# Message passes of a graph network on one core: edges in the order of the adjacency tiles, rows partly gathered and partly picked by TensorE

### Which function is being tuned?

```python
h = x + L0(x, src, dst, edge_weight)          # 3125 nodes, 50000 edges sorted by dst, 64 features
...                                           # L0, L1, L2: three other graph layers, each with a layernorm
def _mpnn_layer(h, efeat, src, dst, W_msg, b_msg, W_app, b_app):      # L3, run twice
    m = relu(concat([h[src], efeat]) @ W_msg + b_msg)                 # 50000 x 64, one row an edge
    agg = segment_sum(m, dst, 3125)
    return relu(concat([h, agg]) @ W_app + b_app) + h
```

### Which lines change?

The message passes no longer use `records_d`, which shrinks to 16 bytes an edge. They take the 728 tiles in pair order, as 91 groups of eight. In a group the first four (every fourth group) or three tiles have their rows gathered by GpSimd. For the others TensorE picks the rows out of the table in SBUF: the source block is fixed within a tile, so a row is a 0/1 matrix (one made by VectorE for the lower 128 nodes, one by ScalarE for the upper) times a slice of the table, two matmuls a tile. The low parts of the sources come from a bfloat16 row in HBM, broadcast to all partitions.

The edges' own terms of both layers are made once, early, in edge order (transposes and matmuls, 98 steps of four tiles), stored to `terms` and scattered by GpSimd in 391 indirect DMAs of 512 bytes an edge into `records_a`, in pair order. That scatter stands between those of `records_p` and `records_d`. `records_a` (47.7 MB) is filled with zeros first, by 26 DMAs. VectorE adds these terms in the passes. Unused slots of `records_p` get sources spread over the nodes in place of 0.

The diff, cut to its core:

```diff
-REC = META + F
+REC = META
...
+TG = 8
+NTG = -(-EC // TG)
+TH = 4
+NTH = -(-EC // TH)
+TR = 3
+MG = 8
+NMG = TP // MG
+MR = 4
+MQ, MREST = NMG // MR, NMG % MR
+LT = -(-TP // P)
+FETCH = [4, 3, 3, 3]
+MPICK = MG - min(FETCH)
...
+        terms = dram("terms", (P * EC, 2 * F))
+        records_a = dram("records_a", (P * TP, 2 * F))
+        low_rows = dram("low_rows", (1, TP * P), BF16)
...
+        def turn_of(l, s):
+            return (MREST * l + s) % MR, MQ * l + (MREST * l + s) // MR
+        def rows_before(l, s):
+            q, _ = turn_of(l, s)
+            before = 2 * ITERS * GRP
+            if l:
+                before += FETCH[q] * len(range(q, NMG, MR))
+            return 16 * (before + FETCH[s % MR] * (s // MR + 1))
+        flat_table = message_table.rearrange("p b d -> p (b d)")
+        halves_of_table = [flat_table[:, h * F:h * F + NB * F] for h in range(2)]
...
+            own_terms = terms.rearrange("(p c) f -> p c f", p=P)
+            def fill_terms(t):
+                sp.dma_start(term_table[:, t:t + AFILL, :],
+                             zeros[:, :].bitcast(FP32).unsqueeze(1).to_broadcast([P, AFILL, 2 * HID])).then_inc(filled_a, 16)
+            sp.wait_ge(zeros_made, 1)
+            def load_own(g):
+                n = min(TG, COLS - g * TG)
+                if g >= TR:
+                    sp.wait_ge(own_turned, min(2 * (g - TR + 1), NTH))
+                sp.dma_start(own_ring[:, g % TR, 0:n, :], own[:, g * TG:g * TG + n, :]).then_inc(own_in[g % TR], 16)
+                if g == NTG - 1:
+                    sp.dma_start(own_ring[0:TAIL, g % TR, n, :], a["edge_attr"][COLS * P:EDGES, :]).then_inc(own_in[g % TR], 16)
+            for g in range(TR):
+                load_own(g)
+            for g in range(NTG):
+                n = min(TG, EC - g * TG)
+                sp.wait_ge(own_copied, min(2 * (g + 1), NTH))
+                sp.dma_start(own_terms[:, g * TG:g * TG + n, :], own_out[:, g % TR, 0:n, :]).then_inc(terms_stored[g % TR], 16)
+                if g + TR < NTG:
+                    load_own(g + TR)
+                if g * AFILL < TP // 2:
+                    fill_terms(g * AFILL)
...
-                    rows_out = tables[n].rearrange("(p b) d -> p b d", p=P)
-                    for k in range(NG):
-                        sp.wait_ge(product_out, PROJ["mpnn1" if g == 2 else "mpnn2"]["index"] * NG + k + 1)
-                        sp.dma_start(rows_out[:, k * GB:(k + 1) * GB, :], t64[:, k * GB:(k + 1) * GB, :])\
-                            .then_inc(table_stored, 16)
-                    with sp.Fori(0, ITERS) as i:
-                        for s in range(RING):
-                            sp.wait_ge(summed, i * RING + (GPP * g + s + 1))
-                            sp.dma_start(attr_ring[:, s, :, :],
+                    def load_group(i, s):
+                        q, _ = turn_of(l, s)
+                        g0 = i * MR + (NMG * l + s + 1)
+                        t0 = i * (MR * MG) + s * MG
+                        sp.wait_ge(picked_lo, g0)
+                        sp.wait_ge(picked_hi, g0)
+                        k = FETCH[s] * P
+                        sp.dma_start(low_ring[:, q, k:], low_rows[:, t0 * P + k:(t0 + MG) * P].to_broadcast([P, MG * P - k]))\
+                            .then_inc(low_in[q], 16)
+                        sp.wait_ge(msg_added, g0)
+                        sp.dma_start(edge_ring[:, q, :, :], tile_terms[:, t0:t0 + MG, :]).then_inc(edge_in[q], 16)
+                    for u in range(NMG):
+                        if u == MR:
+                            rows_out = tables[n].rearrange("(b p) d -> p b d", p=P)
+                            for k in range(NG):
+                                sp.wait_ge(product_out, PROJ["mpnn1" if l == 0 else "mpnn2"]["index"] * NG + k + 1)
+                                sp.dma_start(rows_out[:, k * GB:(k + 1) * GB, :], message_table[:, k * GB:(k + 1) * GB, :])\
+                                    .then_inc(table_stored, 16)
+                        load_group(u // MR, u % MR)
...
+            def load_terms(g):
+                n = min(TG, EC - g * TG)
+                nc.gpsimd.dma_start(term_ring[:, g % TR, 0:n, :], own_terms[:, g * TG:g * TG + n, :]).then_inc(term_in[g % TR], 16)
+            for s in range(TR):
+                pool.wait_ge(terms_stored[s], 16 * len(range(s, NTG, TR)))
+            pool.wait_ge(filled_a, 16 * (TP // 2 // AFILL))
+            load_terms(0)
+            load_terms(1)
+            for g in range(NTG):
+                pool.wait_ge(term_in[g % TR], 16 * (g // TR + 1))
+                for c in range(g * TG, min((g + 1) * TG, EC)):
+                    m = P if c < COLS else TAIL
+                    nc.gpsimd.indirect_dma_start(
+                        out=records_a, out_offset=bass.IndirectOffsetOnAxis(ap=slot_p[0:m, c:c + 1], axis=0),
+                        in_=term_ring[0:m, g % TR, c - g * TG, :], in_offset=None).then_inc(scattered_a[g % TR], 16)
+                if g + 2 < NTG:
+                    if g:
+                        scattered_terms(pool, g - 1)
+                    load_terms(g + 2)
+            scattered_terms(pool, NTG - 1)
...
-                pool.wait_ge(attr_in[h], 16 * (k // 2 + 1) + (16 if k == NQT - 1 else 0))
...
+            for l in range(2):
+                pool.wait_ge(low_copied, 1)
+                pool.wait_ge(table_stored, 16 * NG * (l + 1))
+                for g in range(NMG):
+                    s = g % MR
+                    q, _ = turn_of(l, s)
+                    pool.wait_ge(msg_added, NMG * l + g + 1)
+                    for j in range(FETCH[s]):
+                        t = g * MG + j
+                        nc.gpsimd.indirect_dma_start(
+                            out=row_ring[:, q, j * F:(j + 1) * F], out_offset=None, in_=tables[GATHERS[2 + l]],
+                            in_offset=bass.IndirectOffsetOnAxis(ap=src_at[:, t:t + 1], axis=0)).then_inc(gathered[q], 16)
...
+            def turn_own(u):
+                g, n = u // 2, min(TH, EC - u * TH)
+                if u % 2 == 0:
+                    pe.wait_ge(own_in[g % TR], 16 * (g // TR + 1) + (16 if g == NTG - 1 else 0))
+                if u >= 2:
+                    pe.wait_ge(ownT_out, u - 1)
+                for j in range(n):
+                    k = P if u * TH + j < COLS else TAIL
+                    c = (4 + u % 2) * BANK + j * P
+                    last = nc.tensor.transpose(ps[0:F, c:c + k], own_ring[0:k, g % TR, u % 2 * TH + j, :], ident[0:k, 0:k])
+                last.then_inc(own_turned, 1)
+            turn_own(0)
+            for u in range(NTH):
+                if u + 1 < NTH:
+                    turn_own(u + 1)
+                pe.wait_ge(ownT_out, u + 1)
+                if u >= 2:
+                    pe.wait_ge(own_copied, u - 1)
+                for j in range(min(TH, EC - u * TH)):
+                    k = P if u * TH + j < COLS else TAIL
+                    c = (6 + u % 2) * BANK + j * HID
+                    last = nc.tensor.matmul(ps[0:k, c:c + HID], ownT[:, u % 2, j * P:j * P + k], w_edge[:, :], start=True,
+                                            stop=True, skip_group_check=True)
+                last.then_inc(own_made, 1)
...
-            def turn_attr(l, i, s, first=False):
-                n = NPASS - 2 + l
-                pe.wait_ge(att_loaded[s], i * 16 + 16 * (ITERS * l + 1))
-                if not first:
-                    pe.wait_ge(att_ready, i * RING + (GPP * l + s))
-                pe.sem_inc(pe_steps, 1)
-                for j in range(GRP):
-                    last = nc.tensor.transpose(ps[0:F, ATT0 + j * P:ATT0 + (j + 1) * P], attr_ring[:, s, j, :], ident[:, :])
-                last.then_inc(att_turned, 1)
-            def project_attr(l, i, s, first=False):
-                pe.wait_ge(att_ready, i * RING + (GPP * l + s + 1))
-                if not first:
-                    pe.wait_ge(att_added, i * RING + (GPP * l + s))
-                m0 = MSG0 + BANK * (s % 2)
-                for j in range(GRP):
-                    last = nc.tensor.matmul(ps[:, m0 + j * F:m0 + (j + 1) * F], attrT[:, j * P:(j + 1) * P],
-                                            w_msge[l][:, :], start=True, stop=True, skip_group_check=True)
-                last.then_inc(att_projected, 1)
+            def message_group(l, i, s):
+                q, used = turn_of(l, s)
+                g0 = i * MR + (NMG * l + s + 1)
+                c0 = MSG0 + q * BANK
+                v = offsets(from_at, i, s)
+                pe.wait_ge(msg_added, g0)
+                pe.wait_ge(picked_lo, g0 + MR)
+                pe.wait_ge(picked_hi, g0 + MR)
+                m = FETCH[s % MR]
+                for j in range(m, MG):
+                    for h in range(2):
+                        last = nc.tensor.matmul(ps[:, c0 + j * F:c0 + (j + 1) * F], picks[h][:, q, (j - m) * P:(j - m + 1) * P],
```

(160 more changed lines are left out.)

143 lines of the change are left out of this document (66 added, 77 removed).

### What did one profiled run look like?

One profiled execution on the slowest core, in us unless ns is written; L12 is line 12 of the kernel. 1 busy time (PEld: TensorE's weight loads), 2 busy tenths in 40 slices (PEclk: granted clock), 3 DMA queues, 4 the chain that ended last, 5 costly groups with the idle time before them and its releaser, 6 DMA issues.

```text
span 4682.9 us, 73280 instructions
## 1 busy us (share of the span) xinstructions
PE 3617.4 (77%) x19841; PEld 2882.2 (62%) x19859; DVE 1445.3 (31%) x4804; ACT 1109.8 (24%) x2169; POOL 2439.7 (52%) x2482
## 2 busy tenths in 40 slices
PE   4600069699999989977777656889998999889997
PEld 4600057579478679855554444664556888778886
DVE  8600069670000000154443533431333222132222
ACT  3300027700000000012455575007451111111111
POOL 0777788787200000067774666770004777667774
PEclk8555579999999989955555555559996555555555
DMA  3300014549868888622234333126672222322222
GB/s 144 71 5 2 2 55 173 193 130 318 286 228 272 294 315 284 230 67 53 69 73 90 107 89 75 26 25 215 227 259 47 53 51 53 42 55 53 51 53 36
DMA packets 440793, 570.56 MB, mean 122 GB/s; under 512 B 262635, under 2 KB 288124, under 8 KB 435036
## 3 DMA queue, kind: packets, MB, share of 16 engines
q1 hardware_dynamic: 359804, 472.40, 31.8%
q0 software_dynamic: 79712, 82.19, 9.5%
q10 hardware_dynamic: 1152, 14.48, 0.7%
HBM read 440.99 MB, written 127.84 MB: 121 GB/s over the span
## 4 chain that ended last, share of the span: by engine, by line
POOL 38%; PE 36%; issue 14%; ACT 5%; DVE 4%; DMA 3%; ACTq 1%; POOLq 0%; DVEq 0%; SPq 0%
POOL arena L687 30%; PE ps L821 12%; POOL records_p L645 8%; PE ps L897 6%; PE ps L783 6%; PE ps L845 5%; DMA arena<-adj 1%; ACT arena L1230 1%; PE ps L946 1%; ACT ps L1234 1%; DVE arena L1390 1%; DMA arena<-table,arena 1%; ACT arena L1211 1%; PE ps L1048 1%; ACT arena L1232 1%
## 5 line engine op out<-in xcount | busy, mean ns | idle before, releaser
L687 POOL DMA_INDIRECT arena<-table,arena x1664 | 1581.4, 950 | 998.5 <-issue 501.5
L926 PE MATMUL ps<-arena 128*128 128x64 f32 x3328 | 790.2, 426 | 234.9 <-ACT arena L1270 112.6
L926 PEld LDWEIGHTS ps<-arena 128*128 128x128 f32 x3328 | 733.2, 329 | 319.1 <-issue 308.4
L783 PE MATMUL ps<-arena 128*128 128x256 f32 x1456 | 342.0, 392 | 465.0 <-DVE arena L1581 416.6
L783 PEld LDWEIGHTS ps<-arena 128*128 128x128 f32 x1456 | 277.9, 195 | 530.2 <-issue 493.1
L821 PE MATMUL ps<-arena 128*128 x5000 | 571.4, 278 | 20.2 <-DMA arena<-adj 20.2
L821 PEld LDWEIGHTS ps<-arena 128*128 128x128 f32 x5000 | 569.2, 194 | 23.3 <-DMA arena<-adj 12.8
L666 POOL DMA_INDIRECT records_d<-arena,slot_d x391 | 464.8, 1189 | 121.1 <-issue 118.0
L645 POOL DMA_INDIRECT records_p<-arena,slot_p x391 | 379.3, 970 | 233.9 <-issue 123.0
L676 POOL DMA_DIRECT2D table<-arena x10 | 5.5, 551 | 847.7 <-DVE arena L1714 793.4
L946 PE MATMUL ps<-arena 128*128 128x256 bf16 x728 | 285.1, 392 | 185.3 <-ACT ps L1234 104.6
(11 more groups left out here) (277 smaller groups left out, 3572.7 us busy)
## 6 DMA issues: line engine op xcount, KB each, us to landing
arena<-adj SPq DMA_DIRECT2D x750, 320.0 KB, 3.5
adj<-arena SPq DMA_DIRECT2D x25, 1600.0 KB
arena<-cnt_s SPq DMA_DIRECT2D x50, 800.0 KB, 4.5
arena<-cnt_d SPq DMA_DIRECT2D x50, 800.0 KB, 4.4
arena<-table,arena POOLq DMA_INDIRECT x1664
arena<-records_d SPq DMA_DIRECT2D x104, 256.0 KB, 3.1
records_d<-arena SPq DMA_DIRECT2D x16, 884.0 KB, 13.2
arena<-records_d ACTq DMA_DIRECT2D x8, 1768.0 KB, 9.6
```

Source lines behind the costliest of these rows:

```text
L687: nc.gpsimd.indirect_dma_start(out=msg_ring[:, s, j * F:(j + 1) * F], out_offset=None, in_=tables[n], in_offset=bass.IndirectOffsetOnAxis( ...
L783: last = nc.tensor.matmul(ps[:, bass.ds(cols[j], SB)], to_f[s][:, j, :], from_f[s][:, j, :], start=False, stop=False, skip_group_check=True)
L926: last = nc.tensor.matmul(ps[:, bass.ds(c, d)], sel_ring[:, s, j, :], rhs, start=False, stop=False, skip_group_check=True)
```

### How fast was the old version?

| | before |
|---|---|
| time, median of 3 runs | 4699.85 us (4695.65 to 4704.9) |
| profiled execution: its time, its span | 4684.74 us, 4682.9 us |
| PE busy | 3617.4 us (77%) |
| POOL (GpSimd) busy | 2439.7 us (52%) |
| DVE (VectorE) busy | 1445.3 us (31%) |
| ACT (ScalarE) busy | 1109.8 us (24%) |
| chain that ended last, largest lines | POOL L687 30%, PE L821 12%, POOL L645 8% |

### What was predicted before the run?

The prediction took GpSimd's gathers, with TensorE and VectorE close to level, to bound the message passes at 4.3 us a group. Sum: 4700 - 285 (both passes) + 25 (late adjacency build) + 15 (scatters) = 4455 us, range 4370 to 4580.

### Did it help?

Slower: a run takes 6.9% more time than it did.

The changed kernel takes 5027.67 us (median of 4 executions, 5010.94 to 5030.65), the kernel before beside it 4702.38 us. The ratio is 1.0686, 95% interval 1.0659 to 1.0713: 325 us slower, where 245 us faster was forecast.

The account below looks back on a forecast made before the run.

Parts of the forecast that it names:

- The half clock: Message passes: TensorE was read as running at 1.2 GHz before the change, and its matmuls were priced at 0.23 us each.
- GpSimd's share: Message passes: 296 gathers a pass remain for GpSimd at 1.25 us, 370 us a pass or 4.1 us a group.
- TensorE's term: Message passes: TensorE has 17.5 matmuls a group at 0.23 us each, 4.0 us a group.
- three level engines: Message passes: GpSimd 4.1, TensorE 4.0, VectorE about 3.2 us a group; together 4.3 us a group, 390 us a pass.
- The waits between the engines: Message passes, in the no-gain case: waits cost far more than forecast, 5.3 us a group or 480 us a pass.
- 150 us of late start: Early stages, in the no-gain case: the zero fill costs far more, 150 us of late start and late records.
- way to no gain: Whole kernel: engine waits (5.3 us a group) and zero fill (150 us late) give about 4740 us; no chance stated.
- The early part: Before and beside the dense passes: adjacency build starts 25 us late, new scatters beside dense passes cost 15 us.

### Why was the prediction wrong?

The forecast was 4455 us; the kernel takes 5027.67 us, 325 us more than before. The main cause: in the message passes TensorE has 35 float32 matmul instructions for each group of eight tiles (16 that sum the messages, 19 on average that pick rows out of the table), and it runs them at 1.2 GHz, 0.213 us each, 7.5 us a group and 683 us a pass, where the kernel before took 535 us at the pace of its gathers. Two such passes are 297 of the 343 us between the two profiled executions. The half clock is what turns the gain into a loss: with the pick matmuls widened from 64 to 128 columns, more work and the same result, the clock was 2.4 GHz and the kernel took 4430.49 us, 597 us less than the change and 264 us less than the kernel before.

One row in the profile of the kernel before counts the instructions of a line that the source calls once for each of 832 tiles in the two message passes:

```profile
L970 PE MATMUL ps<-arena 64*128 64x64 f32 x1664 | 382.0, 421 | 2.2 <-ACT arena L1262 2.2
```

Point by point:

- **GpSimd's share was right.** The prediction said that 296 gathers at 1.25 us, 4.1 us a group, are left for GpSimd, and that they would set the pace. The gathers did shrink to that (286 us busy in a pass), but in the change they set nothing: TensorE was busy 663 of 670 us. With the pick matmuls widened they set the pace, 4.2 us a group; with bfloat16 picks they and TensorE were level at 4.3 us.
- **The step that failed is TensorE's term.** The prediction said "17.5 matmuls a group; at the half-clock 0.23 us each that is 4.0 us". The 0.23 us came from a row of 16 instructions in 3.67 us, which belong to a group of eight tiles: a float32 matmul of the source is two instructions. The price of one matmul was 0.43 us, the term 7.5 us in place of 4.0, and with it fell the 4.3 us a group and 390 us a pass that were built on three level engines. The row above had the count: 1664 instructions for 832 tiles. Its mean of 421 ns is the length of one instruction, which overlaps the next; from start to start it was 0.213 us. With half of the pick matmuls left out the kernel took 4648.87 us, where the instruction count at 0.2135 us had given 4660 beforehand.
- **The half clock was seen and taken for a given.** The prediction read 1.2 GHz off the passes before and priced with it, and did not ask what held it there. With TensorE the bound, the clock is worth nearly a factor of two: the 35 instructions of a group took 7.5 us at a granted clock of 0.50 and 4.2 us at 1.00 with 19 of them twice as wide, the latter held by the gathers. That the wide kernel's 4430.49 us lie near the forecast of 4455 us does not bear the prediction out: its 4.0 us for TensorE was half the instructions at half the speed, and the full count at full speed comes to about the same (36 instructions in 4.02 us in the wide kernel). In the kernel before the low clock was free, as its 416 gathers a pass took 1.24 us each and TensorE had time.
- **What kept the clock down** is the 64 columns of the matmuls, not gaps. The changed kernel's TensorE was busy 667 of 670 us in the second message pass at a clock of 0.50, all in 64-column float32 matmuls; its dense passes, with 128 columns and more, ran at 0.97 and 0.99. The kernel with wide picks fell to half speed at the start of each message pass too and was back at full speed 36 instructions later. With the tables and results moved the same way and 64 columns kept, it took 5021.62 us at 0.50. Why more columns raise the clock, and how many it takes, no run shows.
- The Trainium skill, "TensorE: Matmul & The Clock Gate", section "HAM oscillation — how this bites in real kernels", puts the low clock of a kernel with a thin operand down to the waits for transfers between its bursts of matmuls, and advises a loop that keeps TensorE busy, or padding the thin dimension. These runs agree that padding can help, though it was another dimension here, the columns of the picks (4430.49 against 5027.67 us). The explanation by waits fits only the fall in the first message pass, behind a wait of 5.1 us. In the second the clock fell with no gap above 1.49 us since the first, busy 667 of 670 us did not bring it back, and dense pass 0 kept a clock of 0.96 with 29.9 us of waits of up to 3.1 us in it. Here the measurement decides.
- **Another balance of gathers and picks would hardly have saved it at half clock.** With five of eight tiles gathered the kernel took 4853.98 us, GpSimd and TensorE nearly level at 6.5 us a group. The level point, worked out from these two prices and not run, is 6.1 us a group or 555 us a pass, above the 535 us of the kernel before.
- **The waits between the engines** and 150 us of late start were the prediction's way to no gain (5.3 us a group, 4740 us). That was the wrong danger: the same rings, waits and transfers ran at 4.2 us a group with wide picks, and the late start was 33 us by the end of the dense passes.
- **The early part was right in size** (33 us measured by the end of the dense passes, 40 forecast), but in part by luck: the 29 us that pass 4 gave back were not forecast. The adjacency stage ended 14 us late. Dense pass 0 took 187.7 us in place of 146.4, with 30 us of TensorE waiting for the adjacency matrix while the 512-byte terms were scattered beside it at a DMA share of 0.93. Pass 4 gave 29 us back; it had waited 20 us for the matrix while the records of 272 bytes an edge were read, which are 16 bytes now. These causes are read from the traces and were not tried alone. A further 13 us in the typed and hypergraph passes have no cause that was looked for.

### What carries over to other kernels?

Before pricing a matmul, divide the instruction count of its line by the calls in the source: a float32 one was two instructions here, 0.43 us at 1.2 GHz for 64 columns. Where work moves to TensorE, look at the granted clock of the stretch and at the columns of its matmuls; if the clock is half and TensorE will be the bound, try wider instructions, even with columns that are thrown away, or bfloat16 for 0/1 matrices. Two bounds at different engines cross: work both out per group, at both clocks, before choosing a split.

### What did the runs show of the hardware that was not expected?

- TensorE busy 667 of 670 us, in float32 matmuls of 64 columns, stayed at a granted clock of 0.50; with 19 of 35 instructions widened to 128 columns it was 1.00 in both passes from the third group of matmuls on, and four timed executions agree within 24 us.
- From start to start, a 64-column float32 instruction took 0.213 us at 1.2 GHz and 0.108 us at 2.4 GHz (16 in 3.41 and in 1.73 us); one of 128 columns took 0.1145 us at 2.4 GHz (20 in 2.29 us). At these sizes more columns were nearly free.
- A bfloat16 pick took 0.07 us at the granted clock of 0.50 (10 in 0.70 us from start to start), against 0.43 us for the two float32 instructions that it replaces.
